# Causal attention: VectorE adds the mask while it takes the maxima, and diagonal score blocks of four heads share one bank and one mask product

**Trace summary.** The page is one execution under the profiler, slowest core; times in us unless marked ns, Lnnn a source line. Parts: engine busy times, 40 slices in busy tenths (PEclk is TensorE's granted clock), DMA queues, the critical chain, the costliest instruction groups (busy, mean ns, idle before and its releaser), DMA issues. The chain is left out here.

```text
span 2314.4 us, 35514 instructions
## 1 busy us (share of the span) xinstructions
PE 2049.4 (89%) x12848; PEld 1177.8 (51%) x12848; DVE 1574.2 (68%) x3062; ACT 1249.4 (54%) x2370; POOL 570.2 (25%) x589
## 2 busy tenths in 40 slices
PE   5759999999999984746999999999999699999997
PEld 3335555555555543522333333333333289999997
DVE  3457888888888863756888888888888234444443
ACT  2314555555555551112777777777777546555664
POOL 0005777778778782121000000000000000000000
PEclk9758999999999996865999999999999889999999
DMA  6752222322322103561110011000100100000000
GB/s 190 227 154 61 64 51 65 70 51 58 77 51 52 47 15 125 219 235 47 36 35 24 24 31 39 24 24 27 44 24 1 53 10 15 15 15 15 15 10 14
DMA packets 62826, 136.23 MB, mean 59 GB/s; under 512 B 12825, under 2 KB 30593, under 8 KB 62145
## 3 DMA queue, kind: packets, MB, share of 16 engines
q1 hardware_dynamic: 62656, 134.03, 19.4%
HBM read 78.89 MB, written 54.53 MB: 58 GB/s over the span
## 5 line engine op out<-in xcount | busy, mean ns | idle before, releaser
L1229 DVE TENSOR_REDUCE f_part_max<-f_ps_m 128x2 f32<-128x1024 f32 x512 | 602.3, 1220 | 147.3 <-PE f_ps_m L1117 144.8
L1209 ACT ACTIVATE f_probs<-f_ps_s 128x512 f32<-128x512 f32 x1024 | 529.0, 605 | 182.2 <-PE f_ps_s L1146 182.2
L865 ACT ACTIVATE a_probs<-a_ps_s 128x512 f32<-128x512 f32 (+3 forms) x768 | 351.8, 491 | 357.2 <-PE a_ps_s L741 252.0
L886 DVE TENSOR_REDUCE a_part_max<-a_ps_w 128x1 f32<-128x512 f32 (+3 forms) x768 | 385.3, 550 | 96.5 <-PE a_ps_w L688 74.8
L592 POOL TENSOR_TENSOR a_sums<-a_sums,a_probs 128x512 f32<-128x512 f32 (+3 forms) x384 | 376.4, 1009 | 15.3 <-ACT a_probs L865 13.7
L1146 PE MATMUL f_ps_s<-f_q,f_k 64*128 64x512 f32 x1024 | 353.2, 472 | 10.4 <-ACT f_probs L1209 6.2
L1146 PEld LDWEIGHTS f_ps_s<-f_q,f_k 64*128 64x128 f32 x1024 | 142.0, 185 | 337.1 <-ACT f_probs L1209 257.7
L739 PE MATMUL a_ps_s<-a_many,a_one 97*128 97x512 f32 (+3 forms) x768 | 302.9, 415 | 8.1 <-DMA a_many<-a_rows 3.2
L686 PE MATMUL a_ps_w<-a_one,a_many 96*128 96x512 f32 (+3 forms) x768 | 283.9, 412 | 27.7 <-DMA a_one<-k1h 20.8
L1159 PE MATMUL f_ps_o<-f_probs,f_v 128*32 128x512 f32 x2048 | 273.3, 606 | 0.0
L2046 PE MATMUL e_ps_y<-e_w,e_hid 128*128 128x128 f32 x2048 | 239.4, 275 | 0.0
(11 more groups left out here) (183 smaller groups left out, 2044.8 us busy)
## 6 DMA issues: line engine op xcount, KB each, us to landing
a_many<-q1h SPq DMA_DIRECT2D x32, 512.0 KB, 6.6
q1h<-q_hi SPq DMA_DIRECT2D x16, 512.0 KB, 2.7
q1l<-q_lo SPq DMA_DIRECT2D x16, 512.0 KB, 3.7
a_many<-q1l SPq DMA_DIRECT2D x16, 512.0 KB, 8.6
y<-a_y SPq DMA_DIRECT2D x32, 256.0 KB, 2.0
m_y<-y SPq DMA_DIRECT2D x4, 2048.0 KB, 7.9
v<-m_v_ext SPq DMA_DIRECT2D x4, 2048.0 KB, 8.2
f_v<-v SPq DMA_DIRECT2D x16, 512.0 KB, 3.2
```

The lines of the kernel that those rows point to most:

```text
L865: nc.scalar.activation(probs[:, k % NP, j, lo:HALF], ps_s[:, (GH * k + j) % NS, lo:HALF], ACT.Exp, scale=scale).then_inc(exp_done, 1)
L886: dve.reduce_max(part_max[:, i, j, kk:kk + 1], ps_w[:, bank, 0:width], AX.X).then_inc(work_free, 1)
L1209: nc.scalar.activation(probs[:, n % NP, j, :], ps_s[:, m % NS, :], ACT.Exp, scale=scale).then_inc(exp_done, 1)
L1229: dve.reduce_max(part_max[:, h % 2, i, 2 * pair:2 * pair + 2, kk], ps_m[:, place["max", u] % NW, :, :], AX.X).then_inc(max_taken, 1)
```

**Timings so far.**

| what | value |
|---|---|
| median of 3 runs | 2315.14 us (2314.97 to 2317.89) |
| the profiled execution: time, span | 2316.17 us, 2314.4 us |
| mean granted TensorE clock | 0.939 |
| busy: TensorE, VectorE, ScalarE, GpSimd | 89%, 68%, 54%, 25% |
| mask products of the maxima (L688) | 512, 122.0 us busy |
| maxima (L886) | 768, 385.3 us busy |
| exponentials (L865) | 768, 351.8 us busy |

**Reference program.**

```python
attn = jnp.einsum('bqhd,bkhd->bhqk', q_blhd, k_blhd) / jnp.sqrt(HD)
mask = (jnp.arange(l)[None, :] <= jnp.arange(l)[:, None])[None, None]
attn = jax.nn.softmax(jnp.where(mask, attn, neg_inf), axis=-1)
y_blhd = jnp.einsum('bhqk,bkhd->bqhd', attn, v_blhd)
```

**Change tried.** The mask on the maxima's side is no longer a product. A strip of 512 columns in SBUF holds zeros and, in its last 128 columns, the triangle in float32; on diagonal units VectorE adds the strip's last `width` columns to the bank and keeps the maximum in one `tensor_tensor_reduce`, which also writes the sum into a scratch tile. On the scores' side, a diagonal tile's 128 columns of all four heads are packed into one bank (512 columns) with one mask product of 512 columns; what is right of the diagonal is packed by one, two or four heads to a bank. Four tiles thus have 5, 3, 2 and 1 score products in place of 4 each, and ScalarE takes one exponential for each. TensorE's other work of a tile is spread over the tile's products, however many there are.

```diff
-            "mask_q": sb(outer, "mask_q", [P, P], BF16), "mask_k": sb(outer, "mask_k", [P, P], BF16),
+            "strip_q": sb(outer, "strip_q", [P, HALF]), "mask_k": sb(outer, "mask_k", [P, GH, P], BF16),
...
+        if m < 0:
+            UNITS_S.append([(slice(j, j + 1), slice(0, HALF)) for j in range(GH)])
+        else:
+            rest, per = slice((m + 1) * P, HALF), {0: 1, 1: 2, 2: 4, 3: GH}[m]
+            UNITS_S.append([(slice(0, GH), slice(m * P, (m + 1) * P))]
+                           + [(slice(j, j + per), rest) for j in range(0, GH, per) if m < 3])
...
-            eng.wait_ge(exp_done, s * GH * NCT + GH * k + j + 1)
+            eng.wait_ge(exp_done, s * NE + head_done(k, j))
...
-                last = pe.matmul(ps_w[:, bank, 0:width], q, k, start=True, stop=not diag)
-                if diag:
-                    last = pe.matmul(ps_w[:, bank, off:width], c["ident_b"][:, :], c["mask_q"][:, :],
-                                     start=False, stop=True)
-                last.then_inc(work_full, 1)
+                pe.matmul(ps_w[:, bank, 0:width], q, k, start=True, stop=True).then_inc(work_full, 1)
...
+                last = pe.matmul(ps_s[:, m % NS, 0:n], one[buf][0:KROWS, kt * P:(kt + 1) * P],
+                                 many[buf][0:KROWS, heads, ch * HALF + cols.start:ch * HALF + cols.stop],
+                                 start=True, stop=not diag)
                 if diag:
-                    last = pe.matmul(ps_s[:, slot, lo:lo + P], c["ident_b"][:, :], c["mask_k"][:, :],
+                    last = pe.matmul(ps_s[:, m % NS, 0:n], c["ident_b"][:, :], c["mask_k"][:, :, :],
                                      start=False, stop=True)
...
-                    for j in range(GH):
-                        scores(s, buf, k, j)
-                        work(k, j)
+                    for u in range(len(UNITS_S[k])):
+                        scores(s, buf, k, u)
+                        work(k, u)
...
-                dve.reduce_max(part_max[:, i, j, kk:kk + 1], ps_w[:, bank, 0:width], AX.X).then_inc(work_free, 1)
+                if kk == i // 4:
+                    dve.tensor_tensor_reduce(out=masked[:, bank, 0:width], in0=ps_w[:, bank, 0:width],
+                                             in1=c["strip_q"][:, HALF - width:HALF], scale=1.0, scalar=-3e38,
+                                             op0=ALU.add, op1=ALU.max,
+                                             accum_out=part_max[:, i, j, kk:kk + 1]).then_inc(work_free, 1)
+                else:
+                    dve.reduce_max(part_max[:, i, j, kk:kk + 1], ps_w[:, bank, 0:width], AX.X).then_inc(work_free, 1)
```

More of the change, by code:

```diff
@@ L315, in _ @@
             dve.tensor_copy(c["ident_b"][:, :], c["ident"][:, :]).then_inc(consts_made, 1)
-            dve.tensor_copy(c["mask_q"][:, :], masks[:, 0, :]).then_inc(consts_made, 1)
-            dve.tensor_copy(c["mask_k"][:, :], masks[:, 1, :]).then_inc(consts_made, 1)
-            dve.wait_ge(consts_made, 4)
+            dve.memset(c["strip_q"][:, 0:HALF - P], 0.0).then_inc(consts_made, 1)
+            dve.tensor_copy(c["strip_q"][:, HALF - P:HALF], masks[:, 0, :]).then_inc(consts_made, 1)
+            dve.tensor_copy(c["mask_k"][:, :, :],
+                            masks[:, 1, :].unsqueeze(1).to_broadcast([P, GH, P])).then_inc(consts_made, 1)
+            dve.wait_ge(consts_made, 5)
             dve.wait_ge(w1_in, 16)
@@ L463, in attend, with head_done @@
     KROWS = ROW_M + (1 if causal else GH)
+    UNITS_S = []
+    for ch, kt in TILES:
+        m = kt - 4 * ch
+        if m < 0:
[4 more added lines that the diff above has]
+                           + [(slice(j, j + per), rest) for j in range(0, GH, per) if m < 3])
+    FIRST_S = [sum(len(x) for x in UNITS_S[:k]) for k in range(NCT + 1)]
+    NE = FIRST_S[-1]
+    def head_done(k, j):
+        return FIRST_S[k] + max(u for u, (heads, _) in enumerate(UNITS_S[k]) if heads.start <= j < heads.stop) + 1
     ADDED = [sum(kt > 0 for _, kt in TILES[:k + 1]) for k in range(NCT)]
@@ L507, in attend @@
     SHORT = NWK - plan(False, True)[1]
-    assert NCT % NP == 0 and NCT * GH % NS == 0 and (NB == NW or NWK % NW == 0)
+    assert NCT % NP == 0 and (NB == NW or NWK % NW == 0)
     def work_base(s):
@@ L533, in attend @@
         sums = sb("sums", [P, NC, GH, HALF]) if causal else None
+        masked = sb("masked", [P, NW, HALF])
         rec = sb("rec", [P, 4, GH])
@@ L646, in step @@
                     if has_prev:
-                        hold(sp, scores_ready, s * GH * NCT, filled, NFILL, 0)
+                        hold(sp, scores_ready, s * NE, filled, NFILL, 0)
                     load_operands(s + 2, (buf + 2) % NB)
@@ L727, in turn_rec, with scores @@
                 last.then_inc(work_full, 1)
-            def scores(s, buf, k, j):
+            def scores(s, buf, k, u):
                 ch, kt = TILES[k]
[L731 to L739, removed]
+                heads, cols = UNITS_S[k][u]
+                m = s * NE + FIRST_S[k] + u
+                n = (heads.stop - heads.start) * (cols.stop - cols.start)
+                wait_from(pe, exp_done, m - NS + 1)
+                diag = kt >= 4 * ch and u == 0
+                last = pe.matmul(ps_s[:, m % NS, 0:n], one[buf][0:KROWS, kt * P:(kt + 1) * P],
+                                 many[buf][0:KROWS, heads, ch * HALF + cols.start:ch * HALF + cols.stop],
+                                 start=True, stop=not diag)
                 if diag:
-                    last = pe.matmul(ps_s[:, slot, lo:lo + P], c["ident_b"][:, :], c["mask_k"][:, :],
+                    last = pe.matmul(ps_s[:, m % NS, 0:n], c["ident_b"][:, :], c["mask_k"][:, :, :],
                                      start=False, stop=True)
@@ L745, in value_waits @@
             def value_waits(s, buf, rnd, k):
-                pe.wait_ge(exp_done, s * GH * NCT + GH * (k + 1))
+                pe.wait_ge(exp_done, s * NE + FIRST_S[k + 1])
                 if k == 0:
@@ L766, in step, with work @@
                 nbuf, nrnd = after(buf, rnd)
-                def work(k, quarter):
-                    here = uses[k]
-                    for n, kind, what in here[len(here) * quarter // 4:len(here) * (quarter + 1) // 4]:
+                def work(k, u):
+                    here, parts = uses[k], len(UNITS_S[k])
+                    for n, kind, what in here[len(here) * u // parts:len(here) * (u + 1) // parts]:
                         bank = work_bank(not has_prev, buf, n)
@@ L862, in step @@
                         wait_from(act, dve_added, added(s, last, GH - POOL_HEADS))
-                    for j in range(GH):
-                        act.wait_ge(scores_ready, s * GH * NCT + GH * k + j + 1)
-                        nc.scalar.activation(probs[:, k % NP, j, lo:HALF], ps_s[:, (GH * k + j) % NS, lo:HALF],
+                    for u, (heads, cols) in enumerate(UNITS_S[k]):
+                        m = s * NE + FIRST_S[k] + u
+                        nh = heads.stop - heads.start
+                        act.wait_ge(scores_ready, m + 1)
+                        nc.scalar.activation(probs[:, k % NP, heads, cols],
+                                             ps_s[:, m % NS, 0:nh * (cols.stop - cols.start)].rearrange(
+                                                 "p (j n) -> p j n", j=nh),
                                              ACT.Exp, scale=scale).then_inc(exp_done, 1)
```

**Predicted.** TensorE was taken to set the pace at about 44 us a group, VectorE close behind; 2 us less in each of 16 groups makes 32 us, new constants cost under 1 us: 2284 us, range 2248 to 2325.

**Outcome.** Change in run time: -0.48%.

The changed kernel takes 2305.29 us (median of 5 runs, 2299.04 to 2306.84) against 2316.54 us (5 runs, 2314.97 to 2319.26): a ratio of 0.9952, 95% interval 0.9938 to 0.9966. That is 11 us faster; 32 us were forecast.

The account below looks back on a forecast made before the run.

Parts of the forecast that it names:

- TensorE's saving of 4.7 us a group: Causal attention: dropped maxima masks save about 3.1 us, fewer score masks and products about 1.6 us, a group of four heads.
- The 39 us a group that were to be left: Causal attention: TensorE's share of a group after the saving of some 4.7 us, from about 44 us.
- A masked product of 512 columns was put at 0.36 us: TensorE, causal attention: masked every 0.36 us or so, unmasked about 0.235, so a mask costs about 0.13 us at full width.
- TensorE sets the pace of the kernel before: Causal attention before the change: TensorE, busy 193.5 us in 200, is the limit, with VectorE close behind at 169 to 172.
- The masked maximum costs 0.08 us more for writing out its result, 2.6 us a group: VectorE's 32 diagonal maxima a group: sweep costs the same, an extra write-out step 0.08 us each, 2.6 us together.
- VectorE holds about 40 us a group: VectorE's work in an attention group: about 37.7 us before, plus 2.6 us for writing out the accumulated maxima.
- feared it only for the new instruction: VectorE's add with maximum runs 0.25 us longer or stalls on GpSimd: group 46 to 47 us, about 2350 us; slower 0.24.
- A group takes about 42 us, since all but some 2 us of VectorE's idle 6 us would go: Causal attention: VectorE's work of about 40 us plus idle time that stays makes about 42 us a group, 2 us less.
- ScalarE and GpSimd have room: Causal attention: neither engine was expected to limit the changed kernel; GpSimd was busy 151 to 155 us in 200.

**Why the prediction was wrong: VectorE, waiting for GpSimd, takes the place of TensorE.**

The direction was right and the size was not: 2284 us were forecast, 2305.29 us measured, 11 us gained and not 32. The direction was in part luck: 2 us were to come off each group in the steady state, where 0.1 us did, and half of the 11.3 us by which the attention's last negated maximum came earlier was gained in its first group.

**Main cause.** TensorE's saving is real, but VectorE's sums for the denominators, which read two operands from SBUF, wait for GpSimd's sums (1449 ns for 512 columns, 718 ns with GpSimd's sums cut), and VectorE then holds TensorE up (24.3 us of TensorE's waits for the maxima in 480 us, 8.6 us with the cut). With GpSimd's sums cut to 32 columns the change is worth 57 us (2284.19 to 2226.91 us), with them in full 11 us. With VectorE's sums cut and GpSimd's in full, the changed kernel took 2258.70 us, so most of the loss is VectorE's time in its sums and not GpSimd's own load. The trace of the changed kernel shows the waiting in each sum: all 48 of VectorE's sums of 512 columns that add to a running sum start while a GpSimd sum runs, and end 0.55 to 0.58 us after it.

**TensorE's saving of 4.7 us a group: nearly right.** With GpSimd's sums cut, TensorE was busy 41.9 us a group without the change (198.32 us in 200 at 42.3 us a group) and 37.6 us with it (193.51 at 38.9): 4.3 us. The 39 us a group that were to be left are the pace less the saving, and not TensorE's busy time: 193.5 us in 200 at 44 us a group are 42.6 us, less 4.7 37.9. A masked product of 512 columns was put at 0.36 us; the two starts that it was read from (433.80 and 434.18) lie 0.38 us apart, which makes a mask 0.145 us and not 0.13. In the changed kernel itself TensorE's busy time fell from 42.4 to 40.0 us a group, with a granted clock of 0.94 in place of 1.00.

**TensorE sets the pace of the kernel before: right only in part.** With GpSimd's sums cut, that kernel fell from 2312.93 to 2284.19 us without any relief of TensorE.

**The masked maximum costs 0.08 us more for writing out its result, 2.6 us a group: wrong, and too dear.** The read is listed with 81 ns, but lies under sweeps; the maxima took 24.0 us a group before and 23.9 us after.

**VectorE holds about 40 us a group: nearly right, by another sum.** It held 39.0 us (468.6 us busy over the twelve groups from 209.29 to 733.46 us), up from 37.4. The increase is the sums, 9.9 to 11.7 us a group, a growth that the prediction put at nothing: they wait longer for GpSimd's instructions. The 512-column sum of the second chunk's first two tiles, 805 ns on the mean before, took 1465 ns, and 682 ns in the changed kernel with GpSimd's sums cut. The prediction had this cost in its rows (1512 ns) and feared it only for the new instruction, which reads one operand from PSUM and takes 684 ns with GpSimd's sums in full and 685 ns with them cut.

**A group takes about 42 us, since all but some 2 us of VectorE's idle 6 us would go: the step that failed.** A group took 43.7 us in the steady state, 0.1 us less than before. VectorE still stands idle 4.6 us a group (55.6 of the 524.2 us of those twelve groups), not 2. The trace suggests why, though no run isolated it: both engines run a fixed order with four banks between them; while a sum holds VectorE for 1.4 us, TensorE fills the banks and stops, and later VectorE waits for TensorE. TensorE's waits for the maxima and the negated maximum went from 13.4 to 34 us in the same 480 us; with GpSimd's sums cut, the changed kernel had 8.6 us of them.

**ScalarE and GpSimd have room: right for ScalarE, misleading for GpSimd.** GpSimd is busy three quarters of the time (151 to 155 us in 200), and a sum of VectorE that meets one of its sums waits for it (VectorE's running sums of 512 columns took 1449 ns on the mean, and 718 ns with GpSimd's sums cut).

**The order of the packed tiles is not the main cause.** It looked like it: behind the tile whose four heads share a single product, ScalarE stood still for 5.0 us in a group. Yet unpacking that tile alone gave 2308.14 us, and leaving all score tiles unpacked gave 2309.78 us, neither faster than the whole change. The lower granted clock (0.93 to 0.95) is hardly it either: with the scores unpacked it was 0.98 to 0.99 and the time no better, though TensorE had more to do there, and no run changed the clock alone.

**The packing of the scores** alone made no difference that can be told (2310.55 us, ratio 0.9990, 0.9973 to 1.0007); the maxima's half alone had a ratio of 0.9969 (0.9953 to 0.9985).

Left open: which waits make up VectorE's remaining 4.6 us, how the 5.7 us in the first group came about, and how much of the 32 us between the cut of VectorE's sums (2258.70 us) and that of GpSimd's (2226.91 us) is GpSimd's own load. None was tried by itself.

**What to carry to other kernels.**

When the busiest engine is relieved, price the next one at what its instructions take in company: split its groups by form and look for one that takes twice what others of its size take (1512 ns against 683). An idle time of the second engine need not be a reserve where a fixed order with few buffers ties it to the first: here VectorE kept 4.6 us of its 6.4 us a group. And to find out what a relief is worth, take the suspected neighbour away in both kernels, the old one too: here that showed 57 us where the plain comparison showed 11.

**What the runs showed of the hardware.**

- A sum on VectorE with both operands in SBUF waited for the end of a GpSimd sum that was there first: with VectorE's sums cut, one of 32 columns took 1.02 us and ended within 0.1 us of GpSimd's instruction, and in the changed kernel every sum of 512 columns that adds to a running sum ended 0.55 to 0.58 us after the GpSimd sum that it met. Such a sum of 512 columns took 718 ns on the mean with GpSimd's sums cut, and 1449 ns beside them.
- An add of PSUM and SBUF with a running maximum took no longer beside them: 684 ns on the mean at 512 columns with GpSimd's full sums and 685 ns with the cut ones.
- Taking a maximum together with an add, and writing the sum out, cost what the plain reduction cost (684 and 684 ns at 512 columns); the read of the result, 81 ns, lay under sweeps, and a group's maxima took 23.9 us where they had taken 24.0.
